# Slice loads and stores issued elsewhere, SyncE's queue in the planner, and layer 0's score beats split in two

### What is the reference?

```python
def _attn(q_in, k_in, v_in, wq, bq, wk, bk, wv, bv, wo, bo, causal):
    Q = (q_in @ wq + bq).reshape(Bq, Sq, H, HD)
    Kp = (k_in @ wk + bk).reshape(Bq, Sk, H, HD)
    V = (v_in @ wv + bv).reshape(Bq, Sk, H, HD)
    scores = jnp.einsum('bqhd,bkhd->bhqk', Q, Kp) / jnp.sqrt(jnp.float32(HD))
    a = jax.nn.softmax(scores, axis=-1)
    o = jnp.einsum('bhqk,bkhd->bqhd', a, V).reshape(Bq, Sq, Dm)
    return o @ wo + bo

def _moe(x, rw, rb, w1, b1, w2, b2):
    router_weights = jax.nn.softmax(xf @ rw + rb, axis=-1)
    topw, topi = jax.lax.top_k(router_weights, K)
    topw = jax.nn.softmax(topw, axis=-1)
    combine = jnp.zeros((T, E), xf.dtype).at[jnp.arange(T)[:, None], topi].add(topw)
    h = jax.nn.gelu(jnp.einsum('td,edf->etf', xf, w1) + b1[:, None, :], approximate=False)
    eo = jnp.einsum('etf,efd->etd', h, w2) + b2[:, None, :]
    return jnp.einsum('etd,te->td', eo, combine)

# layer 0, for each batch (layer 1 has rmsnorm before each part, and masks)
x = _layernorm(x + _attn(x, x, x, ..., True), ln1_g, ln1_b)
x = _layernorm(x + _attn(x, encoder_output, encoder_output, ..., False), ln2_g, ln2_b)
x = _layernorm(x + _moe(x, router_w, router_b, e_w1, e_b1, e_w2, e_b2), ln3_g, ln3_b)
```

### What does the change do?

It has three parts.

- SyncE's transfers. A slice's result is stored in the same step that made it (before, one slice later). A slice is loaded right after the transpose that frees its buffer, two slices ahead, apart from its expert's weights. An expert group's last result of a round may be left unfinished and go into the next round.
- The planner. `Model` now has a clock for SyncE, `sp`: each transfer takes its issue time there in turn, and lands a fixed time later. All constants of the planner and the stretches of a round that each kind of work is given are new.
- Layer 0's beats. A beat of four scores is replaced by two beats of two scores; beside each come at most two maxima, and only of heads that the beat does not use. They are issued on TensorE after the first half of the scores, before the second half. Layer 1 keeps its beats of four.

```diff
@@ -59,6 +59,8 @@
 TAIL = 68
 
 CHUNKS = SK // BANK
+
+TOGETHER = (2, HG)
 EXPERT_SLOTS = 2
 LAST = 2 * B
...
@@ -149,12 +151,18 @@
 
 ACT_US = {"XS": 0.27, "EH": (1.3, 0.5), "EY": 0.27, "SC": 0.495, "SS": 0.495, "WS": 0.29, "XT": 0.29, "OPT": 0.29, "EF": (0.72, 0.5), "EBT": 0.27, "WV": 0.29}
 
+
+SP_US = {"KD": 8.6, "XL": 1.1, "EL": (1.1, 0.55), "YS": 0.5, "LX": 0.5, "CL": 0.5, "ML": 0.5, "ST": 0.5, "KP": 0.5,
+         "XB": 0.5, "ZF": 0.5}
+LANDS = {"KD": 2.5, "XL": 2.5, "EL": 3.5, "YS": 2.5, "LX": 4.0, "CL": 6.0, "ML": 6.0, "ST": 2.0, "KP": 2.0, "XB": 2.5,
+         "ZF": 3.0}
+
 POOL_US = {"LN2": 3.1, "RM2": 1.5, "RS": 0.75, "SCT": 4.4, "GA": 4.4}
...
@@ -169,7 +177,7 @@
              "OT": ("sct",), "EY": ("ys",)}
 
 
-LENGTH = (127.0, 134.6)
+LENGTH = (124.5058, 138.5608)
 
 
 class Model:
...
@@ -269,7 +278,10 @@
             self.shape = shapes[1]
             if x.kind == "MC":
                 n = [y for y in x.beat if y.kind == "MC"].index(x)
-                self.pe = self.run(begin, WAVE if n % HG else 0.22 + (0.1 if first_wave else 0), 0.053)
+                heads = {y.j for y in x.beat if y.kind == "SC"}
+                beside = len(heads) == 2 and n < 2 and x.j not in heads
+                self.pe = self.run(begin, WAVE if beside or n % HG and len(heads) != 2 else
+                                   0.22 + (0.1 if first_wave and len(heads) != 2 else 0), 0.053)
             elif x.kind in ("SC", "MS", "SS"):
                 self.pe = self.run(begin, MASK, MASK) if shapes[0] == "F" else begin
...
+        if x.kind in SP_US:
+            self.sp = max(self.sp, first) + self.cost(SP_US, x)
+            self.ready[id(x)] = self.sp + LANDS[x.kind]
+            return 0
         self.ready[id(x)] = max(self.pe, first) + self.cost(FILL, x)
         return 0
 
 
 
 
-NEAR, AHEAD, SOON, MOST, SLACK = 0.0571, 179.0, 0.32, 3, 2
-HEAVY, DRY = 0.091, 0.0000
+NEAR, AHEAD, SOON, MOST, SLACK = 0.05219, 47.388, 0.2928, 3, 2
+HEAVY, DRY = 0.10014, 0.00000
 
 
...
@@ -334,8 +350,9 @@
             if x.kind != "MC" and x.beat and x is x.beat[-1]:
                 free = [n for n in range(BANKS) if model.banks[n] <= model.pe + SOON and
                         not any(n in y.banks for y in x.beat)]
-                more = plan.pull(model, pending, min(MOST, len(free)))
+                more = plan.pull(model, pending, min(MOST, len(free)), beat=x.beat)
                 x.beat.extend(more)
+                assert len({y.l for y in x.beat if y.kind == "SC"}) < 2
                 for y in more:
                     y.beat, y.led = x.beat, True
                     model.add(y)
...
+            for x in out[:HG]:
+                x.of.update(q=self.at["qc", p, g // 2], moved=self.at["moved", g])
             if l:
                 out[0].of["mask"] = self.at["mcross", p]
             out.append(self.put("nr", "NR", "mc", l=l, p=p, g=g))
             out.append(self.put(("nc", p, g), "NC", "nr", l=l, p=p, g=g))
...
+
+        out, heads = [], {y.j for y in beat if y.kind == "SC"}
+        beside = len(heads) == 2
+        while len(out) < min(most, 2 if beside else most) and self.groups:
             x = self.groups[0][0]
+            if beside:
+                taken = heads | {y.j for y in out}
+                others = [y for y in self.groups[0][:HG] if y.kind == "MC" and y.j not in taken]
+                if not others:
+                    break
+                x = others[0]
             needs = [y for name, y in x.of.items() if name != "mask"]
             if any(id(y) in pending for y in x.of.values()):
                 break
             if not late and any(model.when(y) > model.pe + SOON for y in needs):
                 break
-            out.append(self.groups[0].pop(0))
+            self.groups[0].remove(x)
+            out.append(x)
             self.pulled += 1
             if self.groups[0][0].kind == "NR":
+                self.groups[0][0].of["mc"] = x
                 self.follow += self.groups.pop(0)
         return out
 
     def behind(self, x):
 
         steps = QT * HG * CHUNKS + HG
-        return self.pulled < steps * (self.batch * NG + x.g + 1 + (x.i + 1) / (KP - 1.5)) - SLACK
+        return self.pulled < steps * (self.batch * NG + x.g + 1 + (x.i + (x.j + 1) / HG) / (KP - 1.5)) - SLACK
 
     def scores(self, l, p, g, kp):
...
@@ -574,6 +602,11 @@
                     sc.of["mask"] = self.at["mcross", p]
             steps.append(sc)
         sums, self.waiting = self.waiting, []
+        pieces, each = [], TOGETHER[l]
+        for n in range(0, HG, each):
+            count = len(sums) if n + each == HG else (len(sums) + 1) // 2
+            pieces.append(beat_of(steps[n:n + each]) + sums[:count])
+            sums = sums[count:]
         for kt in key_tiles(sc):
             step = self.make("WV", l=l, p=p, g=g, i=kp, j=kt, kn=kn, last=kt == KT - 1)
             step.of["sc"] = sc
@@ -582,7 +615,7 @@
             if step.last:
                 self.at["wv"] = step
             self.waiting.append(step)
-        return beat_of(steps) + sums
+        return pieces
 
     def attention(self, t):
 
@@ -590,7 +623,7 @@
         out = []
         for g in range(NG):
             for kp in range(KP):
-                out.append(self.scores(t // B, t % 2, g, kp))
+                out += self.scores(t // B, t % 2, g, kp)
         return out
 
     def moves(self, t):
...
@@ -683,21 +716,27 @@
         self.loaded.add((item, part))
         kind, q, i, l = item
         slot = self.unit[item] % EXPERT_SLOTS
-        out = []
-        if kind == "slice" and part == 0:
-            turn = self.turn[item] = self.turns % 2
-            self.turns += 1
-            out.append(self.put(("slice", q, i), "XL", l=l, g=q, i=i, slot=turn))
-            out[-1].of.update(table=self.at["table", q], sct=self.at["sorted", q], turned=self.at.get(("turned", turn)))
-            if q == i == 0:
-                out[-1].of.update({("zeroed", n): self.at["zeroed", n] for n in range(4)})
+        out = self.fetch(item)
         step = self.put(("load", part, item), "EL", l=l, g=q, i=i, j=part, slot=slot, role=kind)
         step.of["free"] = self.at.get(("free", part, slot))
         if kind == "slice":
             step.of["row"] = self.at["slice", q, i]
         return out + [step]
 
-    def turned(self, item):
+    def fetch(self, item):
+
+        kind, q, i, l = item
+        if kind != "slice" or item in self.turn:
+            return []
+        turn = self.turn[item] = self.turns % 2
+        self.turns += 1
+        step = self.put(("slice", q, i), "XL", l=l, g=q, i=i, slot=turn)
+        step.of.update(table=self.at["table", q], sct=self.at["sorted", q], turned=self.at.get(("turned", turn)))
+        if q == i == 0:
+            step.of.update({("zeroed", n): self.at["zeroed", n] for n in range(4)})
+        return [step]
+
+    def turned(self, item, known):
 
         kind, q, i, l = item
...
@@ -705,7 +744,8 @@
         slot = self.turn[item]
         step = self.at["turned", slot] = self.put(("turned", item), "XS", l=l, slot=slot)
         step.of.update(xl=self.at["slice", q, i], used=self.at.get(("used", slot)))
-        return [step]
+        later = [other for other in known[known.index(item) + 1:] if other[0] == "slice"]
+        return [step] + (self.fetch(later[1]) if len(later) > 1 else [])
 
     def hidden(self, item, p):
 
...
@@ -752,10 +792,10 @@
         self.at["free", 1, unit] = self.at["made", unit] = step
         return out
 
-    def store_sums(self, most):
+    def store_sums(self):
 
         out = []
-        while len(self.stores) > most:
+        while self.stores:
             item, step, slot = self.stores.pop(0)
             kind, q, i, l = item
...
@@ -767,15 +807,16 @@
 
     def experts(self, t, items, coming):
 
-        p, out, behind = t % 2, [], None
+        p, out, behind = t % 2, [], self.unfinished
         known = items + coming
-        for item in known[:2]:
+        for item in known[:1] if behind else known[:2]:
             out += self.load(item, 0) + self.load(item, 1)
+        out += self.load(known[1], 0) if behind and len(known) > 1 else []
         k = 0
         while k < len(items):
             burst = items[k:k + 2] if items[k][3] == 0 else items[k:k + 1]
             for item in burst:
-                out += self.turned(item)
+                out += self.turned(item, known)
             piece = []
             for item in burst:
                 piece += self.hidden(item, p)
@@ -783,17 +824,20 @@
                 if behind:
                     piece += self.result(behind, p)
                     piece += self.load(known[k + 1], 1) if k + 1 < len(known) else []
-                    piece += self.store_sums(1)
+                    piece += self.store_sums()
                 behind = item
                 k += 1
             if items[k - 1][3] == 0:
                 out.append(piece)
             else:
                 out += piece
```

(45 more changed lines are left out.)

### What does the profiler show before the change?

One profiled execution on the slowest core, in us unless ns is written; L12 is line 12 of the kernel. 1 busy time (PEld: TensorE's weight loads), 2 busy tenths in 40 slices (PEclk: granted clock), 3 DMA queues, 4 the chain that ended last, 5 costly groups with the idle time before them and its releaser, 6 DMA issues. The chain is left out here.

```text
span 5193.6 us, 103250 instructions
## 1 busy us (share of the span) xinstructions
PE 4382.5 (84%) x38694; PEld 2471.2 (48%) x38694; DVE 3449.8 (66%) x9566; ACT 2565.1 (49%) x5547; POOL 927.8 (18%) x1093
## 2 busy tenths in 40 slices
PE   7999988778787788878778898898988988888997
PEld 4444544444444444444434454454544544544555
DVE  6787865566565556566556676777776767766873
ACT  2555554555455445544445555444544544454553
POOL 2121211012121211211112111212121111111201
PEclk8899987788888878887879898999998999998998
DMA  3232222212222122222232233223333223333333
GB/s 106 73 80 76 34 62 47 55 36 48 57 52 49 41 46 55 64 51 57 59 72 70 78 72 92 72 72 87 81 83 85 75 74 82 89 96 85 81 102 101
DMA packets 243710, 363.22 MB, mean 70 GB/s; under 512 B 47848, under 2 KB 159232, under 8 KB 243216
## 3 DMA queue, kind: packets, MB, share of 16 engines
q1 hardware_dynamic: 235200, 340.87, 27.1%
q0 software_dynamic: 7680, 15.74, 1.0%
q10 hardware_dynamic: 336, 0.01, 0.0%
HBM read 227.35 MB, written 50.33 MB: 53 GB/s over the span
## 5 line engine op out<-in xcount | busy, mean ns | idle before, releaser
L1568 ACT ACTIVATE probs_c<-b 128x512 f32<-128x512 f32 (+1 forms) x3584 | 1738.7, 573 | 979.2 <-PE b L1168 950.4
L1335 DVE CUSTOM_DVE_ANT_0 b<-b,mcross_q 128x512 f32<-128x512 f32 (+1 forms) x2048 | 1121.9, 605 | 380.3 <-PE b L1056 368.6
L1329 DVE TENSOR_REDUCE chunk_max<-b 128x1 f32<-128x512 f32 x1536 | 975.7, 684 | 566.7 <-PE b L1056 552.7
L1186 PE MATMUL sums<-probs_c,vc 128*32 128x256 f32 x13312 | 1009.5, 422 | 3.2 <-ACT probs_c L1568 2.3
L1056 PE MATMUL b<-kc,qc 32*128 32x512 f32 (+1 forms) x4096 | 866.1, 434 | 126.4 <-ACT slice_sum L1597 35.1
L1056 PEld LDWEIGHTS b<-kc,qc 32*128 32x128 f32 x4096 | 434.8, 199 | 386.3 <-DVE chunk_max L1329 104.1
L1168 PE MATMUL b<-qc,kc 32*128 32x256 f32 (+1 forms) x6656 | 572.1, 357 | 34.2 <-DVE k_lo L1388 5.7
L1158 PE MATMUL b<-mcross_k,ident_b 128*128 128x512 bf16 (+1 forms) x1792 | 492.4, 390 | 79.1 <-ACT probs_s L1563 43.0
L1186 PEld LDWEIGHTS sums<-probs_c,vc 128*32 128x32 f32 x13312 | 362.7, 116 | 388.4 <-issue 190.1
L1168 PEld LDWEIGHTS b<-qc,kc 32*128 32x128 f32 (+1 forms) x6656 | 341.9, 199 | 353.0 <-issue 220.0
L1563 ACT ACTIVATE probs_s<-b 128x512 f32<-128x512 f32 x512 | 277.4, 594 | 339.3 <-PE b L1120 259.0
(11 more groups left out here) (220 smaller groups left out, 5257.1 us busy)
## 6 DMA issues: line engine op xcount, KB each, us to landing
w_in<-in_experts SPq DMA_DIRECT2D x208, 256.0 KB
w_back<-in_experts SPq DMA_DIRECT2D x208, 256.0 KB
kc<-k_hi SPq DMA_DIRECT2D x1024, 50.0 KB
ctxT<-in_ctxT SPq DMA_DIRECT2D x32, 800.5 KB, 5.3
kc<-k_lo SPq DMA_DIRECT2D x512, 50.0 KB
mask_words<-in_mcross SPq DMA_DIRECT2D x32, 800.5 KB
mask_words<-in_mcrossT SPq DMA_DIRECT2D x32, 768.0 KB
slice<-sorted_rows SPq DMA_DIRECT2D x176, 64.0 KB
```

Of the source, the lines that this page charges most:

```text
L1186: last = pe.matmul(acc[HP * j:HP * j + HP, :], T["vc"][x.p][0:x.kn, v0:v0 + HP], probs_of(T, x)[0:x.kn, j, half:half + S], start=x.j == 0, ...
L1329: done = dve.tensor_reduce(best[:, x.i:x.i + 1], tile, AX, ALU.max)
L1335: done = dve.tensor_tensor_reduce(part, part, mask, 1.0, -3e38, ALU.add, ALU.max, best[:, qt:qt + 1])
L1568: act.activation(probs_of(T, x)[0:x.kn, x.j, 0:n], tile[0:x.kn, 0:n], ACT.Exp, scale=SCALE).then_inc(M["a_read"], 1)
```

### How long did it take before?

| | before |
|---|---|
| median of 3 runs | 5209.58 us (5201.38 to 5210.4) |
| the profiled execution, its time | 5194.91 us |
| its span | 5193.6 us |
| TensorE (PE) busy | 4382.5 us, 84% |
| VectorE (DVE) busy | 3449.8 us, 66% |
| ScalarE (ACT) busy | 2565.1 us, 49% |
| GpSimd (POOL) busy | 927.8 us, 18% |
| mean granted TensorE clock | 0.880 of full |

### Did it help?

The edit saved 12.2% of the run time.

| | before | after |
|---|---|---|
| median | 5192.5 us (10 runs, 5183.3 to 5210.4) | 4561.2 us (9 runs, 4542.1 to 4586.8) |
| the profiled execution's span | 5193.6 us | 4544.3 us |
| TensorE busy / idle in the span | 4382.5 / 811.1 us | 4255.7 / 288.6 us |
| mean granted TensorE clock | 0.880 | 0.952 |

After to before is 0.8782, 95% interval 0.8758 to 0.8806: 12.2% faster, 631 us by the medians, where 208 us were forecast. The forecast range reached down to 4890 us.

A forecast was written before the change was run, and what follows sets the result against it. The prediction took TensorE to bound the kernel, busy 4382.5 us of 5193.6 us. From 5209.6 us it took 168 (waits), 25 (beats) and 15 (clock), giving 5001.6, say 5000 us, between 4890 and 5130 us.

The forecast's parts named there:

- the direction, and the place: Faster by over 0.2%, chance 0.87; TensorE waits 248.8 us before slice transposes and 86.7 us before the second expert product.
- that of 336 us of waits only half stays away and the rest returns: TensorE's waits for slices and weights: 168 us stay away, the rest returns as waits for VectorE or ScalarE.
- the loads are late because the old planner did not know the queue: Slice loads and stores queue on SyncE behind key moves that wait for scores, 879.0 us, unknown to the old planner.
- the clock, 15 us forecast: Layer 0's window was granted 0.82, one of layer 1 0.92; a denser layer 0 gets back some 15 us.
- the beats, 25 us gained forecast: Layer 0's maxima and scores: 14 full waves for about 16.3, at most 105 us, counted 25 as pairing often fails.
- case for a slower kernel: Layer 0 pairs do not overlap, maxima go in twos, scores in half-filled waves: 320 us added, 5347 us; slower 0.10.

### Why was the prediction wrong?

**What set the outcome.** SyncE issues all transfers in order, and the expert path asked for its data so late in that order that TensorE stood still for it, at full length and with matmuls at half rate behind each stall. Issuing slice stores and loads where buffers come free, and finishing a round's last expert result in the next round, alone (the new places, below) took the kernel from 5203.2 to 4725.1 us, 478 us and three quarters of the gain; TensorE's waits for slices and weights fell from 336 to 35 us. The parts of that change, each by runs: loads alone 200 us, stores alone 86 us, both together 317 us (ratio 0.9405), the carried result another 169 us.

**Right: the direction, and the place.** The prediction read TensorE's 248.8 us before slice transposes and 86.7 us before the second expert product as loads that queue behind key moves, the groups of twelve small DMAs that place keys. The trace of before shows it move by move: twelve key moves from 1184.97 to 1193.34 us, then slice, `w_in` and, at 1198.00 us, `w_back`, with TensorE idle for 10.00 us until it lands.

**Wrong, the step that failed: that of 336 us of waits only half stays away and the rest returns.** The prediction took TensorE's 336 us of waits for slices and weights, and let half of it come back as waits for VectorE or ScalarE. Nothing returned. Of the 336 us 8.7 were left, so that term is short by 159 us; and TensorE's whole idle time fell by 522.5 us (811.1 to 288.6), so another 195 us of it, which no term of the sum held, went as well. The half had no row behind it: over the span VectorE was busy 66% and ScalarE 49%, and in the 600 us of layer 0 that the prediction quoted 57% and 49%, so no row showed an engine near a limit that would have taken the time back. By the spans of the profiled executions, 649.3 us shorter, the sum of 208 us missed 441: 159 in the named waits, 195 in idle time without a term, and 87 in TensorE's busy time (40 forecast for beats and clock, 126.8 measured).

**Missed: masks behind the same queue, a part of those 195 us.** The prediction counted only waits of TensorE that a DMA ended. VectorE's waits for mask words (69.2 and 61.0 us before) never name TensorE, but TensorE then waits for VectorE's maxima. With the new places already in, giving the planner a clock for SyncE's queue took the kernel from 4725.1 to 4571.0 us, nearly all in layer 1, the layer with mask loads; VectorE's mask waits fell from 161 to 3 us and TensorE's two largest waits for the maxima from 96 to 8 us (they were 47 us before the new places, so part of them had only come up with these). The prediction gave this part no price of its own. Its remark that the loads are late because the old planner did not know the queue is not borne out for slices and weights: with that ignorance untouched, the new places alone removed nine tenths of the named waits. The planner's clock without the new places was not tried.

**Mis-sized: the clock, 15 us forecast, some 150 to 175 us measured.** TensorE's busy time fell by 126.8 us for the same 38694 matmuls, and the mean granted clock rose from 0.880 to 0.952. That is what was left after the beats had taken some back: with the beats of four kept, it fell by 150.8 us with the new places alone (clock 0.930) and by 174.4 us in the whole change (clock 0.945). By the clock's records 870.4 us of TensorE's busy time ran at the half rate before, and 517.7 us with the new places alone. If what took the 352.7 us of difference had run twice as fast, it would have saved 176 us, an estimate that fits the 150.8 us. What a stall costs beyond itself can be read at one place of before: eight matmuls of the second product take 1.06 us ahead of a 10.00 us stall, at a granted clock of 1.00, and 2.05 us behind it, at 0.50: 2.4 and 1.2 GHz. The Trainium skill, "TensorE: Matmul & The Clock Gate", part 1, "The HAM clock gate", has just these two states, half rate after idleness and full rate after activity. The trace agrees, with 2.05 against 1.06 us. Fewer stalls thus pay twice; the prediction took the clock as a by-product of a few per cent of one window.

**Wrong sign: the beats, 25 us gained forecast, 34 to 81 us lost.** The prediction counted full waves, sets of four 32-row matmuls side by side: 16.3 for a head group before, 14 after, and it took off most of the gain for pairs that find no maxima. It counted scores and maxima only. The same edit cuts the weighted sums that follow the scores into two runs, and that had no term. With beats of four put back in the new kernel it takes 4527.0 us, 34 us less than the 4561.2 us of the change; with the old constants, the beats of two made 4571.0 into 4652.3 us. Sixteen sums in one run take 1.07 us, in two runs of eight twice 0.64 us; over layer 0 the sums hold TensorE 535.0 us, and 483.8 us when the beats of four are put back, 51.2 of them for 44.3 us of busy time in all. A pair of heads without maxima also takes 0.50 us for four score matmuls, as long as eight of four heads (0.51 us), but only about one pair in eight is so. The prediction's case for a slower kernel, priced at 320 us, rested on such half-filled waves: they occur, and are the lesser part. The newly fitted constants give 91 us back with beats of two and 44 us with beats of four (4571.0 to 4527.0 us).

**The sum by measured parts**, as ratios to the kernel before: stores and loads 5.9%, the carried result 3.3%, the planner's clock for SyncE 2.8%, the beats -1.5%, the constants 1.6%; together 12.2%. The parts are taken in this order, each on top of the one before, and another order could divide the gain otherwise. How the constants' 1.6% divides among round lengths, weights and places was not tried, nor was SyncE's clock taken out of the finished kernel.

### What carries over to other kernels?

When in-order engines stand still together for microseconds, price the waits at their full length and add the half-rate matmuls behind each one, unless a row shows a second engine near its limit; then look at each transfer's place in the issuing queue, and at what stands before it, before looking at bandwidth. A transfer belongs where its buffer comes free, and the last step before a boundary of the schedule needs other work between its load and its use. Splitting a packed beat into halves pays only if the free halves are really filled and nothing behind it is split along with it: count how often they are filled, and price each run of other matmuls that the split cuts in two.

### What did the runs show of the hardware that was not expected?

- Twelve small key moves (50 KB each) hold SyncE's queue from 1268.33 to 1276.72 us, 8.4 us, or 0.7 us each, for issuing alone; a slice load, a `w_in` or a `w_back` takes 0.33 to 0.35 us. Over these 8.4 us the 16 DMA engines were busy 0.45 of the time, so issuing is the slower part; over the 4.9 us from there to the end of the stall, with the large loads under way, they were busy 0.75.
- After a stall of 10.00 us the next eight matmuls took 2.05 us instead of 1.06 us (granted clock 0.50 and 1.00).
- Four concurrent 32-row score matmuls and two of them take the same time (0.51 us for eight, 0.50 us for four).
- Sixteen weighted sums (128 rows by 32 columns) between 32-row matmuls take 1.07 us in one run and 0.64 us for each half in two.
